# Mean of y from product columns, squares of y on ScalarE, gated products on GpSimd

### Which function is being tuned?

```python
h = layernorm(x) * (1 + ca) + sa
x = x + ga * attention(h)                 # causal, softmax of |scores|
h = layernorm(x) * (1 + cb) + sb
# feed-forward, per row of h:
cluster = argmax(calibrate(h @ cluster_sigs.T))          # 8 clusters
tile = cluster * 8 + argmax(calibrate(h @ sigs.T)[that cluster])   # 64 tiles
comp = tanh(gelu(h @ w1 + b1) @ w2 + b2)                 # 2 numbers
mag = relu(comp @ spline_w1[tile] + spline_b1[tile]) @ spline_w2[tile] + spline_b2[tile]
y = h + mag * directions[tile] * output_scale
mu, var = y.mean(-1), ((y - mu) ** 2).mean(-1)
x = x + gb * ((y - mu) / sqrt(var + 1e-5) * gamma + beta)
```

### Which lines change?

The product of h2 with the feed-forward columns gets one more column, of -1/D, whose result is minus the mean of h2; one unused column of the gathered table becomes minus the mean of the direction. VectorE combines both into minus the mean of y (two small operations). ScalarE squares y less its mean and sums each row (y_sq), and takes the guess of 1/sqrt from that sum. VectorE's bn_stats of y go, and its variance chain becomes one operation. The gated products (ms) and the sums with x2 (base) move to GpSimd; from the fourth pair on a product waits until y of an earlier pair has begun. Group 8 joins the groups whose result is added by an accumulating DMA. The PSUM bank of each use and the order of the work on every engine are laid out anew.

```diff
@@ constants and tiles
-    FW = NCL + NTILES + H
+    MEAN = NCL + NTILES
+    FW = MEAN + 1 + H
...
+        nmu3, guess3 = ([sb(f"{n}_3{q}", [P, PT]) for q in range(2)] for n in ("nmu", "guess"))
...
-        BY_SUM = len(GROUPS) - 2
+        BY_SUM = len(GROUPS) - 1
@@ ScalarE
             def c_fs(g, u):
                 unit = fs_units(g)[u]
                 n_, own = len(unit), slice(unit[0], unit[-1] + 1)
+                need(act, nmu_rdy, g - 1)
                 act.wait_ge(fs_done, fs_before(g) + u + 1)
...
-                A(fs[g % 2][:, own, :], ps[:, :, 0:NCL + NTILES], ACT.Identity)
-                A(pre[g % 2][:, own, :], ps[:, :, NCL + NTILES:FW], ACT.Identity).then_inc(fs_rdy, 1)
+                A(fs[g % 2][:, own, :], ps[:, :, 0:MEAN + 1], ACT.Identity)
+                A(pre[g % 2][:, own, :], ps[:, :, MEAN + 1:FW], ACT.Identity).then_inc(fs_rdy, 1)
...
             def c_ga(g, t):
                 act.wait_ge(ga_done, NT * before(g) + t + 1)
+                need(act, sq_rdy, min(NT * before(g), NT * before(g - 1) + t + 1))
                 need(act, y_rdy, min(NT * before(g), NT * before(g - 1) + t + 1))
...
+            def y_sq(g, t):
+                n = NT * before(g)
+                act.wait_ge(nmu_rdy, g + 1)
+                act.wait_ge(y_rdy, n + t + 1)
+                need(act, ln3_var, g)
+                A(gath[:, t, PAR:GW], y[:, t, :], ACT.Square, bias=nmu3[g % 2][:, t:t + 1],
+                  accum_out=ln3["sq"][:, t:t + 1]).then_inc(sq_rdy, 1)
             def y_gs(g):
-                ln_guess(ln3, slice(0, tiles(g)), ln3_var, g + 1, act_ln3, ln3_guess)
+                own = slice(0, tiles(g))
+                act.wait_ge(sq_rdy, NT * before(g + 1))
...
+                act_ln3.link(act, A(guess, ln3["sq"][:, own], ACT.Ln, bias=eps[:, 0:1], scale=1.0 / D))
+                A(guess, guess, ACT.Exp, scale=-0.5).then_inc(ln3_guess, 1)
@@ GpSimd
-            link(gp.memset(t_full[:, PAR - 1:PAR], 0.0))
+            link(gp.memset(f_sb[:, :, MEAN:MEAN + 1], -1.0 / D))
...
+            def ms(p, s):
...
+                need(pool, v_done, NT * seq(p - 2, s) + NT)
+                if p > 2:
+                    pool.wait_ge(y_rdy, NT * seq(p - 3, 0) + 1)
+                tt(m_ga[p % 2][s][:, :, 0:D], m_sb[:, :, :],
+                   a_row[p % 2][s][:, 0:D].unsqueeze(1).broadcast_to([P, KC, D]), ALU.mult).then_inc(ms_rdy, 1)
+            def base(g, u):
...
+                pool.wait_ge(y_rdy, NT * before(g) + 1)
+                tt(res[:, NT + 2 * u:NT + 2 * u + 2, :], x2[p % 2][s][:, t, :],
+                   gb_row[g % 2][u // 2][:, 1:2, :].broadcast_to([P, 2, D]), ALU.add).then_inc(base_rdy, 1)
@@ VectorE
-            def ms(p, s):
...
-            def base(g, u):
...
             def spl(g, i):
...
+                elif i == 5:
+                    m(tt(mag[:, 0:n_], mag[:, 0:n_], gath[:, 0:n_, 4 * G], ALU.add))
+                elif i == 6:
+                    m(tt(shift[:, 0:n_], mag[:, 0:n_], gath[:, 0:n_, PAR - 1], ALU.mult))
                 else:
-                    m(tt(mag[:, 0:n_], mag[:, 0:n_], gath[:, 0:n_, 4 * G], ALU.add))
+                    tt(nmu3[g % 2][:, 0:n_], shift[:, 0:n_], fs[g % 2][:, 0:n_, MEAN], ALU.add).then_inc(nmu_rdy, 1)
...
-            def y_st(g, t):
-                dve.wait_ge(y_rdy, NT * before(g) + t + 1)
-                dve_ln3.mark(v.bn_stats(ln3["st"][:, t, :], y[:, t, :]))
...
             def y_var(g, i):
-                if i == 0:
-                    dve_ln3.wait(dve)
-                variance(i, dve_ln3, ln3, slice(0, tiles(g)), ln3_var)
+                own = slice(0, tiles(g))
+                dve.wait_ge(sq_rdy, NT * before(g + 1))
+                ts(ln3["var"][:, own], ln3["sq"][:, own], 1.0 / D, EPS, ALU.mult, ALU.add).then_inc(ln3_var, 1)
...
             def oa(g, t):
-                if t == 0:
-                    dve_ln3.wait(dve)
+                dve.wait_ge(nmu_rdy, g + 1)
+                dve.wait_ge(sq_rdy, NT * before(g) + t + 1)
...
             def sd_rest():
                 dve.wait_ge(in_rest, 16 * 14)
+                link(red(t_full[:, PAR - 1:PAR], t_full[:, PAR:GW], X, ALU.add))
+                mark(ts(t_full[:, PAR - 1:PAR], t_full[:, PAR - 1:PAR], -1.0 / D, None, ALU.mult))
```

More of the change, by code:

```diff
@@ L739, in _ @@
[L739 to L743, removed]
+            S_(0, 1, 0)
+            V_(0, 1, 2)
+            for i in range(1, 3):
+                S_(0, 1, i)
+            V_(0, 1, 3)
+            PT_(0, 0, 3)
+            XT(1, 0, 0)
+            AT(0, 0, 2)
+            XT(1, 0, 1)
+            PT_(0, 1, 0)
+            AT(0, 0, 3)
+            PT_(0, 1, 1)
+            AT(0, 1, 0)
+            S_(0, 1, 3)
@@ L779, in _ @@
+            S_(1, 1, 0)
+            HT(1, 0)
+            HD(0)
+            HT(1, 1)
+            for i in range(1, 3):
+                AT(1, 0, i)
+            S_(1, 1, 1)
+            FS(1, 0)
+            S_(1, 1, 2)
+            FS(1, 1)
+            V_(1, 1, 2)
+            PT_(1, 1, 0)
+            AT(1, 0, 3)
+            CM(0)
             V_(1, 1, 3)
@@ L834, in _ @@
                 FS(2, i)
+            for i in range(1, 3):
+                AT(2, 0, i)
             S_(2, 1, 1)
@@ L919, in _ @@
[L919 to L927, removed]
+            AT(3, 1, 1)
+            for i in range(2, 4):
+                PT_(3, 1, i)
+            V_(4, 0, 1)
+            AT(3, 1, 2)
+            G_(4, 0, 1)
+            AT(3, 1, 3)
+            XT(4, 1, 0)
+            for i in range(2, 4):
+                BT(2, i)
@@ new lines, in _ @@
+            HT(7, 3)
+            for i in range(0, 3):
+                FS(7, i)
+            OHT(6, 0)
+            G_(7, 1, 1)
+            OHT(6, 1)
+            for i in range(0, 2):
+                GA(6, i)
+            PT_(7, 0, 1)
+            V_(7, 1, 1)
+            GA(6, 2)
+            AT(7, 0, 1)
+            GA(6, 3)
+            V_(7, 1, 2)
+            GA(6, 4)
+            PT_(7, 0, 2)
+            for i in range(5, 8):
+                GA(6, i)
+            S_(7, 1, 0)
+            PT_(7, 0, 3)
@@ L1203, in _ @@
                 GA(9, i)
-            BT(9, 1)
+            for i in range(0, 2):
+                BT(9, i)
         @block.scalar
@@ L1446, in _ @@
+            c_xh(1, 0)
+            b_abs(1, 0, 3)
+            c_xh(1, 1)
+            for i in range(2, 4):
+                b_exp(1, 0, i)
+            c_xh(1, 2)
+            b_pt(1, 0, 1)
+            c_xh(1, 3)
+            for i in range(0, 2):
+                b_g(1, 1, i)
+            b_pt(1, 0, 2)
+            elo(0)
+            b_pt(1, 0, 3)
+            c_h2(1, 0)
+            b_abs(1, 1, 0)
+            c_h2(1, 1)
+            a_gs(2)
             gelu_table()
[L1447 removed]
@@ L1533, in _ @@
-            b_pt(2, 0, 2)
+            c_xh(2, 6)
+            for i in range(0, 2):
+                c_h2(2, i)
+            a_gs(3)
+            c_xh(2, 7)
+            for i in range(2, 4):
+                c_ga(0, i)
+            b_pt(2, 0, 1)
+            b_exp(2, 0, 3)
+            a_xh(3, 0, 0)
+            b_g(2, 1, 1)
+            for i in range(2, 4):
+                c_h2(2, i)
+            a_xh(3, 0, 1)
+            b_abs(2, 1, 0)
+            c_fs(2, 0)
+            a_xh(3, 0, 2)
+            b_pt(2, 0, 2)
@@ new lines, in _ @@
+            b_abs(4, 0, 3)
+            c_oht(3, 0)
+            for i in range(0, 2):
+                c_fs(4, i)
+            b_exp(4, 0, 2)
+            c_fs(4, 2)
+            ecl(4)
+            c_oht(3, 1)
+            c_ga(3, 0)
+            b_abs(4, 1, 0)
+            a_gs(5)
+            b_exp(4, 0, 3)
+            for i in range(1, 4):
+                c_ga(3, i)
+            b_pt(4, 0, 1)
+            c_ga(3, 4)
+            b_abs(4, 1, 1)
+            for i in range(5, 8):
+                c_ga(3, i)
@@ new lines, in _ @@
+            c_xh(5, 6)
+            b_exp(5, 0, 1)
+            b_g(5, 1, 0)
+            c_h2(5, 0)
+            c_xh(5, 7)
+            c_h2(5, 1)
+            b_g(5, 1, 1)
+            for i in range(2, 4):
+                c_h2(5, i)
+            c_fs(5, 0)
+            b_exp(5, 0, 2)
+            c_oht(4, 0)
+            for i in range(1, 3):
+                c_fs(5, i)
+            ecl(5)
+            b_exp(5, 0, 3)
+            c_ga(4, 0)
+            c_oht(4, 1)
+            b_abs(5, 1, 0)
@@ L1939, in _ @@
                 c_h2(9, i)
+            tanh(8)
+            exp_table()
+            for i in range(0, 2):
+                y_sq(7, i)
             for i in range(0, 2):
@@ L1959, in _ @@
                 c_ga(9, i)
+            for i in range(0, 4):
+                y_sq(9, i)
             y_gs(9)
@@ L2049, in _ @@
                 ay(7, i)
+            ay(8, 0)
+            for i in range(0, 2):
+                base(9, i)
         @block.vector
@@ new lines, in _ @@
+            b_ri(2, 0, 2)
+            b_ttr(2, 1, 1)
+            b_st(2, 0, 1)
+            y_var(0, 0)
+            b_x2(2, 0, 2)
```

(239 more changed lines are left out.)

3089 lines of the change are left out of this document (1344 added, 1745 removed), and 16 rows, old and new, of the table BANK.

### Where does the old version spend its time?

The page is one execution under the profiler, slowest core; times in us unless marked ns, Lnnn a source line. Parts: engine busy times, 40 slices in busy tenths (PEclk is TensorE's granted clock), DMA queues, the critical chain, the costliest instruction groups (busy, mean ns, idle before and its releaser), DMA issues.

```text
span 448.4 us, 7857 instructions
## 1 busy us (share of the span) xinstructions
PE 398.0 (89%) x2107; PEld 309.7 (69%) x2107; DVE 381.2 (85%) x1464; ACT 305.8 (68%) x670; POOL 32.8 (7%) x77
## 2 busy tenths in 40 slices
PE   8999999999999998999999999999999978947120
PEld 8786776886787787786877687768777765736110
DVE  4785548789989988999889888898889999998996
ACT  1435767886998599769983798478956885755420
POOL 4000061000000011000101001010101010001110
PEclk9999999999999999999999999999999999966555
DMA  7723503033003243430428004432314144007153
GB/s 226 233 57 92 144 5 118 0 119 111 8 2 118 95 94 59 131 96 24 72 93 190 24 2 90 136 97 32 62 57 99 20 70 72 1 1 118 27 75 109
DMA packets 32907, 35.66 MB, mean 80 GB/s; under 512 B 3370, under 2 KB 28448, under 8 KB 32864
## 3 DMA queue, kind: packets, MB, share of 16 engines
q1 hardware_dynamic: 25024, 27.15, 19.6%
q0 software_dynamic: 7536, 7.48, 12.1%
q10 hardware_dynamic: 304, 0.54, 0.4%
HBM read 19.36 MB, written 15.79 MB: 78 GB/s over the span
## 4 chain that ended last, share of the span: by engine, by line
PE 78%; DVE 9%; ACT 7%; issue 5%; DMA 1%; DVEq 0%; ACTq 0%
PE bank L610 14%; PE bank L627 13%; PE bank L587 12%; PE bank L600 12%; PE bank L649 7%; PE bank L618 4%; PE bank L636 3%; PE bank L575 3%; PE bank L689 3%; PE bank L680 2%; DVE y L2316 1%; DVE res L2330 1%; ACT gath L1365 1%; DVE y L2293 1%; ACT xhat L1256 1%
## 5 line engine op out<-in xcount | busy, mean ns | idle before, releaser
L627 PE MATMUL bank<-v,probsT 128*128 128x257 f32 x320 | 79.3, 382 | 2.0 <-ACT probsT L1293 0.9
L610 PE MATMUL bank<-h,g 128*128 128x128 f32 (+3 forms) x256 | 78.6, 434 | 0.0
L627 PEld LDWEIGHTS bank<-v,probsT 128*128 128x128 f32 x320 | 58.1, 190 | 14.7 <-issue 3.7
L600 PE MATMUL bank<-m_ga,h 128*128 128x258 f32 x256 | 65.4, 382 | 2.1 <-ACT onehotT L1359 1.6
L587 PE MATMUL bank<-h,a_sb 128*128 128x512 f32 x128 | 60.0, 594 | 0.0
L600 PEld LDWEIGHTS bank<-m_ga,h 128*128 128x128 f32 x256 | 46.2, 190 | 13.5 <-issue 5.1
L610 PEld LDWEIGHTS bank<-h,g 128*128 128x128 f32 x256 | 42.7, 190 | 16.4 <-issue 9.3
L2032 POOL DMA_DIRECT2D out<-res x14 | 17.9, 1280 | 346.8 <-DVE res L2330 255.1
L1282 ACT ACTIVATE bank<-bank,v 128x128 f32<-128x128 f32 (+1 forms) x64 | 31.8, 498 | 15.7 <-PE bank L610 15.5
L1287 ACT ACTIVATE probs<-probs,negmax 128x128 f32<-128x128 f32 (+1 forms) x64 | 35.8, 562 | 6.3 <-DVE negmax L2145 6.0
L1306 ACT ACTIVATE wide<-x,nmr,rstd 128x256 f32<-128x256 f32 x64 | 35.2, 594 | 4.1 <-DVE nmr L2090 4.1
(11 more groups left out here) (183 smaller groups left out, 792.4 us busy)
## 6 DMA issues: line engine op xcount, KB each, us to landing
x<-in_L_attn_x SPq DMA_DIRECT2D x16, 512.0 KB, 3.9
out<-x SPq DMA_DIRECT2D x14, 512.0 KB, 5.0
out<-res POOLq DMA_DIRECT2D x14, 512.0 KB, 6.3
gb_row<-gate_rows SPq DMA_DIRECT2D x16, 256.0 KB, 3.4
a_row<-gate_rows SPq DMA_DIRECT2D x14, 256.0 KB, 3.6
out<-res SPq DMA_DIRECT2D x2, 512.0 KB, 3.5
wide<-in_L_wmod SPq DMA_DIRECT2D x1, 768.0 KB, 8.2
wide<-in_L_wmod ACTq DMA_DIRECT2D x1, 512.0 KB, 5.8
```

The costliest lines, as they stand in the source:

```text
L600: last = mm(ps[:, 0:VW], h[s][:, c, t * P:(t + 1) * P], m_ga[p % 2][s][:, c, :], start=(c == 0), stop=(c == KC - 1))
L610: last = mm(ps[:, 0:w], g[s][:, c, t * P:(t + 1) * P], h[s][:, c, 0:w], start=(c == 0), stop=(c == KC - 1))
L627: last = mm(ps[:, 0:D + 1], probsT[s][t][:, j * P:(j + 1) * P], v_sb[s][:, j, 0:D + 1], start=(j == 0), stop=(j == t))
```

### What were the times without the change?

| what | value |
|---|---|
| median of 3 runs | 448.58 us (447.64 to 449.85) |
| profiled execution, its own time | 450.27 us |
| its span in the trace | 448.4 us |
| TensorE matmuls busy | 398.0 us (89%) |
| VectorE busy | 381.2 us (85%) |
| ScalarE busy | 305.8 us (68%) |
| GpSimd busy | 32.8 us (7%) |
| chain that ended last, by engine | PE 78%, DVE 9%, ACT 7%, issue 5%, DMA 1% |

### What was expected?

TensorE was taken to bound 80 to 320 us, VectorE's backlog and the last group's chain the rest. Statistics 10, small operations 2, sums 2.7 and products 2 made 17 us, of which 12 to 13 come back: 436 us, range 427 to 446.

### What happened to the run time?

New time over old: 0.9833, so faster.

The kernel after takes 441.44 us in the median of four runs (441.02 to 442.74); the kernel before, run beside it, 448.87 us (447.64 to 449.85). The ratio is 0.9833, with a 95% interval of 0.9802 to 0.9863: 7.4 us less. Part of the scatter goes with TensorE's granted clock: executions of the kernel before took 449.1 to 450.0 us at a mean clock of 0.946 and 447.7 to 448.1 at 0.956. At the same mean clock of 0.952 the kernel before took 448.2 to 448.8 us and the kernel after 441.8, so the clock accounts for less than 1 us of the 7.4.

The account below looks back on a forecast made before the run.

Parts of the forecast that it names:

- ahead of 320 us, work taken off VectorE is worth nothing: From 80 to 320 us TensorE is busy 236.9 of 240 us, so less VectorE work buys almost nothing.
- the gain lies after 320 us: In the last 128 us, VectorE's backlog and the last group's routing chain set the end; 12 to 13 us come off.
- 17 us off VectorE after 320 us: In the last four groups, 24 tiles of y, VectorE loses 17 us of its 116.6 us of work.
- the work moved to GpSimd: Gated products and sums leave VectorE; GpSimd takes an estimated 1.4 us per product, sixteen times, far ahead of use.
- Statistics: After 320 us, the statistics of y over 24 tiles, 420 ns each, take 10 us off VectorE.
- Sums: After 320 us, the sums with the residual, each at about a product's price, take 2.7 us off VectorE.
- Small operations: After 320 us, five of about 160 ns removed and two added per group take 2 us net off VectorE.
- Products: After 320 us, gated products at 684 ns each take 2 us off VectorE.
- only part of the saved time comes back: Of 17 us, 12 to 13 come back: the last group's chain stays and its waits grow where VectorE no longer fills them.
- ScalarE has room: Squaring 64 tiles costs some 38 us, about 24 between 80 and 320 us, where 49 are left; slack after.
- The strongest way to the other side: ScalarE near 90% between 80 and 320 us starves TensorE by 12 to 15 us: 453 us; chance of slower 0.11.

### Why was the prediction right, and where its size was off?

The prediction said 436 us with a range of 427 to 446; the kernel took 441.4 us. Its direction and its mechanism held: ahead of 320 us TensorE sets the pace, and the gain comes behind it, from VectorE's time. The gain was 7.4 us where 12.6 were forecast, and the sum that led there had several terms wrong.

**The main cause.** The kernel is faster because VectorE has less to do after 320 us: 110.8 us instead of 116.6, mostly through the 0.33 us that each statistic of y occupied. In the new order that time is used. With 64 dead statistics put back into the new order the kernel took 453.0 us, 4 us more than before the change, and the last tile of attention came 4.7 us later. Less work is not enough, though. With the statistics left out of the old order the kernel took 446.8 us, only 2.4 us less than before, and about 1 us of that went with a higher granted clock of TensorE; VectorE's idle time after 320 us grew from 11.8 to 16.8 us instead. That the new order and the new banks make the difference is inferred from these two kernels. The new order with the old split of the work was not run, and the shorter variance chain and the accumulating DMA of group 8 were not tested apart. What in the old order holds it was not found: giving the last group's scores a clear way (a PSUM bank of their own for the transposes that stood still for 4.9 us, and the normalisation ahead of other groups' work) brought nothing, 449.5 us with the statistics and 446.3 us without.

**Right: ahead of 320 us, work taken off VectorE is worth nothing.** TensorE was busy for 236.8 of 240 us after the change and 236.9 before. Leaving the statistics out of the old order moved the last tile of attention by 0.2 us. Added work is not free there: with the 64 dead statistics in the new order TensorE was busy for 235.0 us.

**Right: the gain lies after 320 us, but not in the last group's chain.** The last tile of attention comes 3.8 us earlier, with TensorE idle between 320 us and that tile for 3.4 us instead of 7.0, and the last scores end 7.3 us earlier, at 402.8 instead of 410.0 us. The chain of the last group behind them took 38.2 us and before 38.4, since the stall described next lies in it.

**Wrong: 17 us off VectorE after 320 us.** Measured were 5.8. The largest mis-sized term is the work moved to GpSimd, which was taken as simply saved: while GpSimd worked on its products and sums, VectorE's operations stood still for 5.9 us after 320 us, 2.77 at the products and 3.18 at the sums. The other terms, by the time that they add to VectorE's busy time, were these. Statistics: 10.7 us for the 10 forecast, by luck, as 32 tiles of y lie there and not 24, and each statistic takes 0.33 us of busy time and not 0.42. Sums: 2.4 us for 2.7. Small operations: about 1 us for 2. Products: nothing for 2, as the last product of the kernel before ended at 315 us. That makes 14.1 us; less 5.9 it is 8.2, and the other 2.4 us are explained only in part: an operation whose record overlaps the one before it adds 0.08 us less to the busy time, and 422 of 445 did so in the kernel before and 321 of 389 in the kernel after.

**Wrong: only part of the saved time comes back.** The prediction turned 17 us of work into 12 to 13 us of time, since waits would grow. The waits after 320 us shrank, from 11.8 to 10.1 us, and the time fell by more than the work, 7.5 us in the traces for 5.8. So luck has a share in the total: a saving forecast three times too large was turned into time at 0.74 us for each, where the traces have 1.3.

The sums were the dearer part of the stalls: they met three scalings of y on the chain that sets the end, which took 4.45 instead of 1.28 us. With the two sums back on VectorE the kernel took 439.3 us, with the sixteen products back 439.5 us, with both back 438.1 us. The products cost VectorE 10.6 us in stalls over the whole kernel, and 10.7 us when it does them itself, so moving them brought nothing. In the traces the gain of the kernel with the products back is not theirs: its last scores end at nearly the same time (402.5 us, 402.8 with the products on GpSimd), but its sums started 0.3 us later and missed the scalings. Holding the products back until VectorE begins to read PSUM for y did not prevent the stalls, since a product lasts 1.36 us, one such read only 0.47 us, and the next operation with two operands from SBUF is met. What the kernel would take without the holding back was not tried.

During the products an operation with two operands from SBUF took 0.87 instead of 0.22 us and another 2.43 instead of 0.48, while statistics of one operand kept their 0.41 us and the operations that read PSUM their 0.47. The Trainium skill, page "SBUF — State Buffer", section "Who interferes with whom", says that VectorE and GpSimd share one pair of ports as an exclusive lock, that a VectorE instruction with two SBUF inputs contends with a GpSimd instruction that reads SBUF, and that one with at most one SBUF input does not, unless it runs in a two-port mode. The trace agrees for the operations named. One operation with a single operand from SBUF, the small variance, was held for 1.63 us instead of 0.17 in the kernel whose squares cover 8 columns; whether it ran in such a mode no run here shows.

**Right: ScalarE has room.** The squares took 502 ns and 192 ns more for reading the sum, 44 us in all; ScalarE's busy time rose by 28.5 us and TensorE's rows did not feel it. With the squares over 8 columns instead of 256 the kernel took 440.1 us, and even that small gain came with the last scores at the higher clock and a shorter stall at the end. The strongest way to the other side, ScalarE starving TensorE, did not come about.

### What carries over to other kernels?

Work moved from VectorE to GpSimd frees VectorE only if no operation of VectorE with two operands from SBUF comes up while the GpSimd instruction lasts; count a stall at up to the time of the GpSimd instruction (1.36 us here), not of VectorE's (0.48). A term of busy time is counted where it lies: the products that the kernel before had done by 315 us could save nothing behind it. Time freed on an engine that looks like the limit of a stage need not shorten it: leaving the work out of the old order tests that before the change is costed. Where variants differ by one or two microseconds, compare first whether their traces meet the same stalls and the same clock at the end.

### What was not expected of the hardware?

Two GpSimd instructions back to back can hold one VectorE operation through both: the sums ran from 430.37 to 433.37 us, and a scaling that takes 0.48 us elsewhere and whose record begins at 430.00 us ended only at 433.66. Whether such a stall is met hangs on tenths of a microsecond: in the kernel with the products back on VectorE the sums started 1.3 instead of 0.8 us behind the first of the three scalings, and these took 1.35 us again instead of 4.45.

TensorE's granted clock after its last long stretch differs between variants of one kernel: it was 0.50 at 397 to 400 us with the sums alone back on VectorE and 1.00 with the products back as well, after the same matmuls with nearly the same gaps in front (3.08 and 3.09 us, then 0.96 and 1.14), and that made 1.9 us for the same sixteen matmuls on the chain that sets the end. In the old order the same stretch took 4.8 us with the statistics and 2.5 without, again at 0.50 and 1.00. Differences of this size between two variants need the clock's column beside them.
